# Two attentions with their row maxima kept in half groups of 512 queries, the bf16 split of the maxima on GpSimd

## The chip, the core and the metric

The kernel is one program on one core of a Trainium2 chip. The metric is the device time of one execution in microseconds (us); lower is better. The core has five engines that run their own instruction streams and meet at semaphores: PE (TensorE, matmuls into PSUM), DVE (VectorE), ACT (ScalarE), POOL (GpSimd) and SP (SyncE, which here issues nearly all DMAs).

## The reference, cut to what matters

The reference is a chain of four layers over an input of 4 batches, 1024 tokens and 128 features: a layer with causal attention, a mixture of eight experts, a selective scan, and a layer with a gated attention. The change touches the two attentions and nothing else.

```
scores = einsum('bhqd,bhkd->bhqk', q, k) / sqrt(HD)
scores = where(causal, -inf, scores)
attn_w = softmax(scores, axis=-1)
attn = einsum('bhqk,bhkd->bhqd', attn_w, v)
...
l = where(key_mask[:, None, None, :], logits, -inf)
a = softmax(l, axis=-1)
return einsum('bhqk,bhkd->bqhd', a, v)
```

Both have 16 heads of 8 features. The first attention is causal. The second has no causal mask, but a few register queries that are computed under both token masks; the kernel treats these as 32 extra query columns per head, called "x".

## The kernel before, in words

Each attention works on 64 pairs of batch and head, in 16 groups of four heads (`GH`). The softmax needs the maximum of each row of scores before the exponentials, and scores are computed twice for that.

**Maxima.** For a block of 128 queries and up to 512 keys, PE computes scores with queries on the partitions (`pe_max`, L435, for the x columns L423; in the causal attention with small mask matmuls L443), for two heads at a time, into two of three PSUM banks `SA`. DVE reduces each bank to a column of maxima in `m_cat` (`dve_max`, L556). Such a pair of matmuls and its two reduces is called a unit here. A group has 24 units in the first attention (`NP1`; widths 128 to 512) and 33 in the second (all 512 wide, the last is x). A unit's first bank is free again when the reduce three banks back has read it.

**Rows of maxima.** When all units of a group are reduced, `dve_rows` joins the key halves into `m_col` (L562), PE transposes `m_col` into `SA[0]` (L412), DVE negates it out of PSUM (L565) and splits it into three bf16 parts in four dependent instructions (L569 to L576). SP then copies the parts with six DMAs (`sp_rows`, L382) to three extra rows of the group's query tile `QF`, below the 50 rows that hold the queries. The matmul of the second pass then subtracts the maximum by itself.

**Second pass.** `pe_scores` (L466, L458 for x) computes scores with keys on the partitions; ACT takes the exponential of two heads in one instruction (L528, L524 for x); `pe_values` (L497, L490 for x) multiplies by the values. One pass over the key blocks of a group, for the queries 0 to 511, then x, then 512 to 1023, is called a step. It has `NQ` places: 12 in the first attention, 17 in the second. At place n PE does values(n), then the units planned there, then scores(n + 2), then again units planned there. The wait for the rows stands ahead of a group's scores(0).

**The order.** A list `plan` spreads units of the next groups evenly over the places of a step: in step g first the units `LEAD` = 10 and later of group g + 1, then its `dve_rows`, then the first 10 units of group g + 2. Ahead of step 0 stand all units of group 0 and 10 of group 1, which is called the lead. DVE runs the same list.

**SP and POOL.** In each step `sp_step` issues in this order: the store of the first output half (and of x), the rows of the next group, a wait for the end of the step, the loads of the group three ahead (`sp_load`, L372 to L375), the store of the last output half. POOL copies the values of that later group (`pool_v`, L658), once a step has ended.

```
items = [(1, i) for i in range(LEAD, NP1)] + [None, (1, NP1), None] + [(2, i) for i in range(LEAD)]
for n, item in enumerate(items):
    if item:
        plan[n * 2 * NQ // len(items)].append(item)
```

Of the kernel before, what the change touches and what calls it, by code (L numbers as in the profile page):

```python
# [31 lines left out]
P = 128  # L32
# [35 lines left out]
def build(nc, a, out):  # L68
# [11 lines left out]
    with ExitStack() as ctx:  # L80
# [45 lines left out]
        m_cat = sb("m_cat", [P, 2, 40])  # L126
        m_col = sb("m_col", [P, P])
        m_neg = sb("m_neg", [40, 2, P])
        m_parts = sb("m_parts", [40, 3, 3, P], BF16)
# [139 lines left out]
        QW = GH * S + GH * XQ  # L269
# [14 lines left out]

        def q_cols(p, j, at, n):

            return QF[p][:, j * S + at:j * S + at + n]

        def x_cols(p, j):

            return QF[p][:, GH * S + j * XQ:GH * S + (j + 1) * XQ]

        def attention(tag, causal):
# [3 lines left out]
            s1 = []  # L297
            for pr in range(2):
                for qt in range(QT):
                    for half in range(2):  # L300
                        width = min(CH, P * (qt + 1) - CH * half) if causal else CH
                        if width > 0:
                            s1.append((pr, qt, half, width, causal and width == P * (qt + 1) - CH * half))
            if NX:
                s1.append(("x", None, None, CH, False))
# [23 lines left out]
            assert len(regular) % 2 == 0 and NU % 3 == 0  # L329
# [15 lines left out]
            LEAD = 10  # L345
            plan = [[] for _ in range(2 * NQ)]
            items = [(1, i) for i in range(LEAD, NP1)] + [None, (1, NP1), None] + [(2, i) for i in range(LEAD)]
            for n, item in enumerate(items):
                if item:
                    plan[n * 2 * NQ // len(items)].append(item)  # L350

            sems = {k: sem(f"{tag}_{k}") for k in (
                "scores1", "x_half", "scores1_read", "m_ready", "m_turned", "m_chain", "m_split",
# [3 lines left out]
            m_rows = [sem(f"{tag}_m_rows{p}") for p in range(NB)]  # L357
# [3 lines left out]
            NM = 32 + NX  # L361
# [7 lines left out]
            def sp_load(sp, gi, p):  # L369
                for j in range(GH):  # L370
                    r = RT * (j % 2)
                    sp.dma_start(KP[p][r:r + HR, j // 2, :], scratch_k[gi * GH + j, :, :]).then_inc(loaded[p], 16)  # L372
                    sp.dma_start(q_cols(p, j, 0, S)[r:r + HR, :], scratch_q[gi * GH + j, :, :]).then_inc(loaded[p], 16)
# [4 lines left out]
            def sp_rows(sp, gi, p):  # L378
                sp.wait_ge(sems["m_split"], gi + 1)
                for t in range(3):  # L380
                    for r in (HR + t, RT + HR + t):
                        sp.dma_start(QF[p][r:r + 1, 0:NM * P], m_parts[0:NM, p, t, :]).then_inc(m_rows[p], 16)  # L382
# [20 lines left out]

            def pe_max(pe, gi, p, k, i):

                base = gi * (NU + 1)
                if i == 0:
                    pe.wait_ge(loaded[p], k * LOAD)
                if i == NP1:
                    pe.wait_ge(sems["scores1_read"], base + NU - 1)  # L410
                    pe.wait_ge(sems["m_ready"], gi + 1)
                    nc.tensor.transpose(SA[0][:, 0:P], m_col[:, :], w["ident"][:, :]).then_inc(sems["m_turned"], 1)  # L412
                    return
                pr, qt, half, width, diag = s1[i]
                if pr == "x":
                    pe.wait_ge(s_xrows[p], 16 * GH)
                    pe.wait_ge(sems["scores1_read"], base + 1 + 2 * i - 1)
                    for first in range(2):
                        for half in range(2):
                            par = half if first else 1 - half  # L420
                            rows = slice(RT * par, RT * par + HR)
                            for j in (par, par + 2):
                                mm = nc.tensor.matmul(SA[(2 * i + half) % 3][32 * j:32 * j + XQ, :], x_cols(p, j)[rows, :],  # L423
# [6 lines left out]
                for par in range(2):  # L430
                    u = 2 * i + par
                    pe.wait_ge(sems["scores1_read"], base + 1 + max(0, u - 2))
                    rows = slice(RT * par, RT * par + HR)
                    dst = SA[u % 3]
                    mm = nc.tensor.matmul(dst[:, 0:width], q_cols(p, 2 * pr + par, qt * P, P)[rows, :],  # L435
                                          KP[p][rows, pr, half * CH:half * CH + width], start=True, stop=not diag)
                if diag:
                    for part in range(2):
                        for par in range(2):
                            dst = SA[(2 * i + par) % 3]  # L440
                            rows = slice(RT * par, RT * par + RT)
                            at = width - P + 64 * part
                            mm = nc.tensor.matmul(dst[:, at:width], w["ident_h"][rows, part, :], w["mask_qk_h"][rows, part, 64 * part:P],  # L443
# [57 lines left out]
            def pe_step(pe, gi, p, k, ahead):  # L501

                def maxima(items):
                    for d, i in items:
                        if d <= ahead:
                            pe_max(pe, gi + d, (p + d) % NB, k + (p + d) // NB, i)

# [36 lines left out]
            def dve_max(dve, gi, p, i):  # L544
                if i == NP1:
                    dve_rows(dve, gi, p)
                    return
                dve.wait_ge(sems["scores1"], gi * NP1 + i + 1)
                pr, qt, half, width, _ = s1[i]
                for par in range(2):  # L550
                    if pr == "x":
                        dst = m_cat[:, par, 32:33]
                    else:
                        at = QT * (2 * pr + par) + qt
                        dst = m_cat[:, half, at:at + 1]
                    nc.vector.tensor_reduce(dst, SA[(2 * i + par) % 3][:, 0:width], AX.X,  # L556
# [1322 lines left out]
```

## Time and profile before

| | us |
|---|---|
| median of 3 runs | 2851.88 (2848.68 to 2852.79) |
| profiled execution, its own time | 2851.15 |
| its span, first to last instruction | 2849.4 |
| first attention: first reduce to last output copy | 124.64 to 639.29 |
| second attention: first reduce to last output copy | 2011.86 to 2773.55 |
| DVE busy over the span | 2097.7 (74%) |
| PE busy over the span | 2129.3 (75%) |
| ACT busy over the span | 1532.7 (54%) |

The profiled execution lies 0.73 us below the median, and 1.75 us of it lie outside its span. Shares over the whole span mix stages: the layers between the attentions have other limits and are not touched. What counts is what each engine does inside the two attention stages.

### The profile page before, as it was taken

Reading aid. Unit: us, or ns where it says so; the run is one execution under the profiler, and the core shown is the slowest. Engines: PE = TensorE matmul, PEld = TensorE weight load, DVE = VectorE, ACT = ScalarE, POOL = GpSimd, SP = SyncE. Lnnn points to the kernel's source line nnn. Section 1 sums busy time; section 2 is a strip of 40 time slices with the busy share of each in tenths; the row PEclk is TensorE's granted clock in tenths of the full one; section 3 lists DMA queues with packets and bytes.
Section 4 is the critical chain, followed back from the end, with each engine's and each line's share of the span. In section 5 each row is a group of like instructions: output and inputs, shape, how many; then the busy total and the mean of one; then the engine's idle time right before and its main releaser. Section 6 shows DMA issues by size and latency. Waiting matters only on the chain. (4 is left out here: it accounts for less than half of the span.)

```text
span 2849.4 us, 37244 instructions
## 1 busy us (share of the span) xinstructions
PE 2129.3 (75%) x13695; PEld 776.3 (27%) x13695; DVE 2097.7 (74%) x3322; ACT 1532.7 (54%) x2156; POOL 529.9 (19%) x407
## 2 busy tenths in 40 slices
PE   5478888886787847466666666666699999999984
PEld 2233333332232447122222122222122222222222
DVE  3578888856768325497697796796789999999933
ACT  4336666673443425354554444544067777777784
POOL 0100000002324054264063162262100000000000
PEclk8679999998898868699799799898589999999996
DMA  4531111103000012000100101001100110101003
GB/s 120 142 115 45 52 49 42 56 27 94 0 0 0 0 55 61 18 0 0 45 0 17 28 0 41 3 1 44 43 21 26 40 37 26 37 26 41 25 17 90
DMA packets 101101, 105.76 MB, mean 37 GB/s; under 512 B 28408, under 2 KB 72792, under 8 KB 100576
## 3 DMA queue, kind: packets, MB, share of 16 engines
q1 hardware_dynamic: 98880, 99.27, 12.0%
q0 software_dynamic: 2048, 4.20, 0.5%
q8 instruction: 107, 1.75, 0.3%
q14 instruction: 66, 0.54, 0.1%
HBM read 49.25 MB, written 52.56 MB: 36 GB/s over the span
## 5 line engine op out<-in xcount | busy, mean ns | idle before, releaser
L556 DVE TENSOR_REDUCE m_cat<-ps 128x1 f32<-128x512 f32 (+3 forms) x1824 | 1037.2, 628 | 118.1 <-PE ps L435 49.2
L528 ACT ACTIVATE work<-ps 128x1024 f32<-128x1024 f32 (+3 forms) x896 | 786.5, 932 | 436.6 <-PE ps L466 262.6
L435 PE MATMUL ps<-work 50*128 50x512 bf16 (+3 forms) x1792 | 539.1, 380 | 165.0 <-DVE m_cat L556 80.9
L497 PE MATMUL ps<-work 128*32 128x512 f32 (+3 forms) x3584 | 440.3, 563 | 0.9 <-ACT work L528 0.5
L1655 POOL TENSOR_TENSOR work<-work 128x1024 f32<-128x1024 f32 x128 | 301.2, 2353 | 427.5 <-DVE work L1608 410.0
L1608 DVE TENSOR_TENSOR_SCAN work<-ps,work 128x512 f32<-128x512 f32 x256 | 315.5, 1250 | 19.0 <-ACT ps L1510 5.0
L435 PEld LDWEIGHTS ps<-work 50*128 50x128 bf16 x1792 | 139.0, 93 | 694.3 <-DVE m_cat L556 575.0
L466 PE MATMUL ps<-work 53*128 53x512 bf16 (+3 forms) x1792 | 297.3, 359 | 15.7 <-ACT work L528 9.4
L1427 PE MATMUL ps<-work,w_ident 128*128 128x512 f32 x512 | 255.0, 621 | 71.2 <-POOL work L1655 70.8
L1510 ACT ACTIVATE ps<-work,a_neg 128x512 f32<-128x512 f32 x256 | 176.4, 692 | 94.3 <-DVE work L1608 85.5
L658 POOL COPY work<-v_tok 128x256 f32<-128x256 f32 x32 | 12.6, 400 | 1070.2 <-PE ps L497 1070.2
L1420 PE MATMUL ps<-bc_parts,w_bc_sel 96*128 96x512 bf16 x256 | 83.3, 409 | 129.9 <-ACT work L1516 66.2
L1597 DVE TENSOR_TENSOR work<-work,ps 128x1024 f32<-128x1024 f32 x128 | 149.0, 1206 | 5.1 <-PE ps L1420 5.1
L184 ACT ACTIVATE work<-ps 128x512 f32<-128x512 f32 x72 | 43.0, 597 | 198.1 <-PE ps L172 198.1
L1427 PEld LDWEIGHTS ps<-work,w_ident 128*128 128x128 f32 x512 | 93.7, 194 | 200.1 <-POOL work L1655 127.8
L1516 ACT COPY work<-ps 128x1024 f32<-128x1024 f32 x64 | 64.8, 1012 | 150.8 <-PE ps L1420 150.8
L201 DVE TENSOR_TENSOR work<-ps,work 128x512 f32<-128x512 f32 x64 | 44.3, 692 | 131.1 <-ACT work L195 131.1
L466 PEld LDWEIGHTS ps<-work 53*128 53x128 bf16 x1792 | 93.4, 95 | 125.3 <-ACT work L528 90.3
L172 PE MATMUL ps<-work,w_centre_w 128*128 128x512 f32 x128 | 85.7, 807 | 51.7 <-DVE work L820 13.6
L955 ACT ACTIVATE work<-ps,w_cols 128x512 f32<-128x512 f32 x64 | 44.0, 687 | 107.5 <-PE ps L917 107.5
L443 PE MATMUL ps<-w_mask_qk_h,w_ident_h 64*128 64x128 bf16 (+1 forms) x1024 | 97.8, 212 | 0.0
L917 PE MATMUL ps<-work,w_w_x 128*128 128x512 f32 x128 | 73.8, 659 | 31.4 <-DVE work L996 31.4
(250 smaller groups left out, 2465.7 us busy)
## 6 DMA issues: line engine op xcount, KB each, us to landing
scratch_o<-work SPq DMA_DIRECT2D x64, 256.0 KB, 2.1
work<-scratch_k SPq DMA_DIRECT2D x128, 100.0 KB
work<-scratch_q SPq DMA_DIRECT2D x128, 100.0 KB
scratch_q<-work SPq DMA_DIRECT2D x96, 128.0 KB, 2.4
scratch_k<-work SPq DMA_DIRECT2D x96, 128.0 KB, 2.4
w_W<-in_W SPq DMA_DIRECT2D x2, 2048.0 KB
work<-scratch_o SPq DMA_DIRECT2D x16, 256.0 KB, 5.3
v_tok<-scratch_o SPq DMA_DIRECT2D x16, 256.0 KB, 5.7
```

Source lines behind the costliest of these rows:

```text
L172: nc.tensor.matmul(centred[c], w["centre_w"][:, :], src[c], start=True, stop=True).then_inc(s["centred"], 1)
L435: mm = nc.tensor.matmul(dst[:, 0:width], q_cols(p, 2 * pr + par, qt * P, P)[rows, :], KP[p][rows, pr, half * CH:half * CH + width], start= ...
L443: mm = nc.tensor.matmul(dst[:, at:width], w["ident_h"][rows, part, :], w["mask_qk_h"][rows, part, 64 * part:P], start=False, stop=part == 1)
L466: mm = nc.tensor.matmul(SB[pr][:, par, off:CH], KP[p][rows, pr, kc * P:(kc + 1) * P], q_cols(p, 2 * pr + par, qh * CH + off, CH - off)[row ...
L497: mm = nc.tensor.matmul(OB[32 * j:32 * j + 32, off:CH], VP[p][:, kc, j, :], src, start=(kc == 0), stop=(kc == lastk[qh]))
L528: nc.scalar.activation(EB[slot_at[n]][pr][:, :, off:CH], SB[pr][:, :, off:CH], ACT.Exp, scale=SCALE).then_inc(sems["exp_done"], 1)
L556: nc.vector.tensor_reduce(dst, SA[(2 * i + par) % 3][:, 0:width], AX.X, ALU.max).then_inc(sems["scores1_read"], 1)
L1427: mm = nc.tensor.matmul(ps[:, 4 + 2 * i + c, :], w["ident"][:, :], HC[i][:, c * CH:(c + 1) * CH], start=(k == 0), stop=(k == DS - 1))
L1510: nc.scalar.activation(DA[h], DL[i][:, h * CH:(h + 1) * CH], ACT.Exp, scale=a_neg[:, i * DS + k:i * DS + k + 1]).then_inc(cs["da"], 1)
L1597: nc.vector.tensor_tensor(DBU[i], DU[i], b_rows, ALU.mult).then_inc(cs["dbu"], 1)
L1608: nc.vector.tensor_tensor_scan(hs[:, part], DA[h], DBU[i][:, part], hs[:, CH - 1:CH] if h else 0.0, ALU.mult, ALU.add).then_inc(cs["half"], 1)
L1655: nc.gpsimd.tensor_tensor(HC[i], HS[k % 2][i], CR[k % 2], ALU.mult).then_inc(cs["hc"], 1)
```

## The change

A group's maxima are made in two half groups. The list of units is sorted by query half: first all units of the queries 0 to 511 (in the second attention with x at their end), then those of 512 to 1023. Each half has its own `m_cat` columns, its own `m_col` maximum, its own transposition, its own 16 or 17 rows and its own six DMAs and semaphore; scores wait for their half only. The four instructions of the bf16 split go from DVE to POOL (`pool_split`). The transposition gets a place of its own in the round of three banks, behind the first unit of the next half, and the read from PSUM (`dve_turned`) follows that unit's reduces. The plan goes by costs: `LEAD` becomes 29 units in the first attention and 26 in the second, and counts from the first unit of a group on; each unit goes to the place where its share of the cost falls due. The query tile is laid out in halves, and so the query load writes two runs of 512 columns for each row.

```
+            for qh in range(2):
+                for pr in range(2):
+                    for qt in range(qh * QT // 2, (qh + 1) * QT // 2):
...
+            cost1 = [2 * (u[3] + 70) for u in s1]
+            cost2 = [200 if u[0] == "x" else CH - u[2] + 70 for u in s2]
+            SPARE = 9600
+            begin = sum(cost2[:s2.index((1, 0, 0, False))]) / sum(cost2)
+            lead_cost = max(sum(cost1[:NI[0]]), sum(cost1) * (1 - begin)) + SPARE
+            LEAD = next(n for n in range(2 * NP1) if sum((cost1 + cost1)[:n]) >= lead_cost)
...
             def sp_step(sp, gi, p, rows, load):
+                sp_rows(sp, gi, p, 1)
                 for o in range(NO - 1):
                     sp_store(sp, gi, o)
                 if rows:
-                    sp_rows(sp, gi + 1, (p + 1) % NB)
+                    sp_rows(sp, gi + 1, (p + 1) % NB, 0)
...
+                if i == 1 and gi > 0:
+                    pe_turn(pe, gi - 1, 1)
+                if i == NI[0] + 1:
+                    pe_turn(pe, gi, 0)
...
             def pe_scores(pe, gi, p, k, n):
-                if n == 0:
-                    pe.wait_ge(m_rows[p], k * MROWS)
                 qh, kc, off, diag = s2[n]
+                if kc == 0:
+                    pe.wait_ge(m_rows[qh][p], k * MROWS)
...
+                if at == 0 and gi + qh > 0:
+                    dve_turned(dve, gi - 1 + qh, 1 - qh)
+                if at == NI[qh] - 1:
+                    dve.wait_ge(sems["scores1_read"], gi * NU + 2 * i + 2)
+                    nc.vector.tensor_tensor(m_col[:, 0:NM[qh]], m_cat[:, qh, 0, 0:NM[qh]], m_cat[:, qh, 1, 0:NM[qh]],
+                                            ALU.max).then_inc(sems["m_ready"], 1)
...
+            def pool_split(pool, gi, p, qh):
+
+                k = 3 * (2 * gi + qh)
+                pool.wait_ge(sems["m_read"], 2 * gi + qh + 1)
+                nc.gpsimd.tensor_copy(m_parts[:, qh, p, 0, :], m_neg[:, qh, 0, :]).then_inc(sems["m_chain"], 1)
+                pool.wait_ge(sems["m_chain"], k + 1)
+                nc.gpsimd.tensor_tensor(m_neg[:, qh, 1, :], m_neg[:, qh, 0, :], m_parts[:, qh, p, 0, :],
+                                        ALU.subtract).then_inc(sems["m_chain"], 1)
...
+                    for g in range(GROUPS):
+                        t["pool_split"](pool, g, g % NB, 0)
+                        if 0 < g <= GROUPS - NB:
+                            pool.wait_ge(sems["pv_done"], g * NQ)
+                            pool_v(pool, g + NB - 1, (g - 1) % NB)
+                        t["pool_split"](pool, g, g % NB, 1)
```

On DVE in the second attention, one group before:

```order
L556 TENSOR_REDUCE m_cat<-ps 128x1 x66
L562 TENSOR_TENSOR m_col<-m_cat 128x33
L565 TENSOR_SCALAR m_neg<-ps 40x128
L569 CAST m_parts<-m_neg 40x128
L571 TENSOR_TENSOR m_neg<-m_neg,m_parts 40x128
L574 CAST m_parts<-m_neg 40x128
L576 TENSOR_TENSOR m_parts<-m_neg,m_parts 40x128
```

and now (L607 is the reduce, L613 the joining into `m_col`, L618 the read from PSUM):

```order
L607 TENSOR_REDUCE m_cat<-ps 128x1 x32
L613 TENSOR_TENSOR m_col<-m_cat 128x17
L607 TENSOR_REDUCE m_cat<-ps 128x1 x2
L618 TENSOR_SCALAR m_neg<-ps 20x128
L607 TENSOR_REDUCE m_cat<-ps 128x1 x30
L613 TENSOR_TENSOR m_col<-m_cat 128x16
L607 TENSOR_REDUCE m_cat<-ps 128x1 x2
L618 TENSOR_SCALAR m_neg<-ps 20x128
```

The four instructions of the split have left DVE, the joining and the read stand there twice, and a unit's two reduces stand between them.

On PE in the second attention, from the transposition of a first half (L455) to the next group's scores(0), which is the last row and reads that half's rows (L487 is a unit, L517 scores, L548 values):

```order
L455 MATMUL ps<-w_ident,m_col 128x128
L487 MATMUL ps<-work 128x512 x2
L517 MATMUL ps<-work 128x512 x4
L487 MATMUL ps<-work 128x512 x2
L548 MATMUL ps<-work 32x512 x4
L487 MATMUL ps<-work 128x512 x2
L517 MATMUL ps<-work 128x512 x4
L487 MATMUL ps<-work 128x512 x2
L548 MATMUL ps<-work 32x512 x4
L487 MATMUL ps<-work 128x512 x2
L517 MATMUL ps<-work 128x512 x4
```

Five units stand between the two. From the transposition of a second half to scores(9), which reads that half's rows, there are eight. Before, one transposition served the group, with seven units between it and the next group's scores(0).

On SP in the first attention, the end of a step and the start of the next, before (L391 stores an output half, L382 copies rows, L372 and L373 load keys and queries):

```order
L391 DMA scratch_o<-work 128x512
L382 DMA work<-m_parts 1x32x128 x6
L372 DMA work<-scratch_k 50x1024
L373 DMA work<-scratch_q 50x1024
L372 DMA work<-scratch_k 50x1024
L373 DMA work<-scratch_q 50x1024
L372 DMA work<-scratch_k 50x1024
L373 DMA work<-scratch_q 50x1024
L372 DMA work<-scratch_k 50x1024
L373 DMA work<-scratch_q 50x1024
L391 DMA scratch_o<-work 128x512 x2
L382 DMA work<-m_parts 1x32x128 x6
```

and now (L436, L427, L415 and L417 in the same roles):

```order
L427 DMA work<-m_parts 1x16x128 x6
L415 DMA work<-scratch_k 50x1024
L417 DMA work<-scratch_q 50x2x512
L415 DMA work<-scratch_k 50x1024
L417 DMA work<-scratch_q 50x2x512
L415 DMA work<-scratch_k 50x1024
L417 DMA work<-scratch_q 50x2x512
L415 DMA work<-scratch_k 50x1024
L417 DMA work<-scratch_q 50x2x512
L436 DMA scratch_o<-work 128x512
L427 DMA work<-m_parts 1x16x128 x6
L436 DMA scratch_o<-work 128x512
```

The rows of a group's second half stand behind the eight loads and the last store of the step before.

## Rows read from the trace of the kernel before

**Rows 1.** Page, part 1: busy us, share, instructions of an engine.

```profile
PE 2129.3 (75%) x13695; PEld 776.3 (27%) x13695; DVE 2097.7 (74%) x3322; ACT 1532.7 (54%) x2156; POOL 529.9 (19%) x407
```

**Rows 2.** Two stretches: length; PE, PEld, DVE, ACT, POOL busy; clock, DMA share, GB/s.

```profile
300.00:400.00 100.00, 88.37 (x1048) 35.97 (x1043) 85.00 (x181) 64.64 (x87) 1.20 (x3) 1.00 0.15 46
...
2300.00:2400.00 100.00, 92.16 (x792) 23.33 (x789) 95.99 (x164) 74.55 (x81) 0.96 (x3) 1.00 0.14 41
```

**Rows 3.** DVE in order of time, second attention, one group's end: start, length.

```profile
2330.24 1.29 DVE L556 TENSOR_REDUCE m_cat<-ps 128x1 f32<-128x512 f32 x2 [0.49 <-PE ps L423]
2331.57 0.20 DVE L562 TENSOR_TENSOR m_col<-m_cat 128x33 f32<-128x33 f32 x1
2332.25 0.28 DVE L565 TENSOR_SCALAR m_neg<-ps 40x128 f32<-40x128 f32 x1 [0.48 <-PE ps L412]
...
2333.39 0.28 DVE L576 TENSOR_TENSOR m_parts<-m_neg,m_parts 40x128 bf16<-40x128 f32 x1
2334.36 39.71 DVE L556 TENSOR_REDUCE m_cat<-ps 128x1 f32<-128x512 f32 x64 [0.69 <-PE ps L435]
```

**Rows 4.** ACT's output copies, second attention, steps 1, 14 and 15, first half.

```profile
2143.62 0.58 ACT L541 COPY work<-ps 128x512 f32<-128x512 f32 x1 [0.71 <-PE ps L497]
...
2719.76 0.59 ACT L541 COPY work<-ps 128x512 f32<-128x512 f32 x1 [0.71 <-PE ps L497]
...
2756.02 0.58 ACT L541 COPY work<-ps 128x512 f32<-128x512 f32 x1
```

**Rows 5.** DVE in order of time, the lead of the second attention.

```profile
2011.86 44.41 DVE L556 TENSOR_REDUCE m_cat<-ps 128x1 f32<-128x512 f32 x64 [7.99 <-PE ps L435]
...
2060.66 13.79 DVE L556 TENSOR_REDUCE m_cat<-ps 128x1 f32<-128x512 f32 x20
```

**Rows 6.** POOL, groups by line and shape: busy us, mean ns.

```profile
L1655 POOL TENSOR_TENSOR work<-work 128x1024 f32<-128x1024 f32 x128 | 301.2, 2353 | 427.5 <-DVE work L1608 410.0 <-ACT work L1516 10.5
L1024 POOL TENSOR_TENSOR work<-work 128x512 f32<-128x512 f32 x28 | 46.4, 1656 | 159.6 <-DVE work L996 159.6
L1330 POOL COPY work<-work 128x132 f32 x39 | 11.7, 300 | 0.0
```

**Rows 7.** SP's row copies: 33 rows, second attention, last group; 32 rows, first.

```profile
2732.57 4.74 SPq L382 DMA_DIRECT2D work<-m_parts  x6
...
342.82 3.69 SPq L382 DMA_DIRECT2D work<-m_parts  x6
```

**Rows 8.** PE's wait for the rows in Rows 7's first line, order of time.

```profile
2738.67 0.10 PEld L466 LDWEIGHTS ps<-work 53*128 53x128 bf16 x2 [0.90 <-DMA work<-m_parts]
```

**Rows 9.** The stretch of one row copy, first attention (columns of Rows 2).

```profile
342.70:351.40 8.70, 7.56 (x114) 3.73 (x114) 6.64 (x16) 4.37 (x9) 0.00 (x0) 1.00 0.04 8
```

**Rows 10.** DVE in order of time, lead of the first attention, group 1's units.

```profile
157.08 0.47 DVE L556 TENSOR_REDUCE m_cat<-ps 128x1 f32<-128x128 f32 x2
...
168.12 1.02 DVE L556 TENSOR_REDUCE m_cat<-ps 128x1 f32<-128x384 f32 x2 [0.15 <-PE ps L443]
```

**Rows 11.** ACT's output copies, first attention, steps 0, 14 and 15.

```profile
182.62 0.59 ACT L541 COPY work<-ps 128x512 f32<-128x512 f32 x1
...
601.76 0.59 ACT L541 COPY work<-ps 128x512 f32<-128x512 f32 x1
...
626.17 0.59 ACT L541 COPY work<-ps 128x512 f32<-128x512 f32 x1
```

**Rows 12.** DVE in order of time, first attention, behind a group's rows.

```profile
343.45 0.49 DVE L556 TENSOR_REDUCE m_cat<-ps 128x1 f32<-128x128 f32 x2 [0.65 <-PE ps L443]
344.75 0.76 DVE L556 TENSOR_REDUCE m_cat<-ps 128x1 f32<-128x256 f32 x2 [0.81 <-PE ps L443]
```

**Rows 13.** SP and PE, first attention: step's loads, last store, then scores(4).

```profile
321.60 0.30 SPq L372 DMA_DIRECT2D work<-scratch_k  x1
...
324.57 8.70 SPq L391 DMA_DIRECT2D scratch_o<-work  x2
...
329.86 0.38 PE L466 MATMUL ps<-work 53*128 53x512 bf16 x1
```

More of the change, by code:

```diff
@@ L268, in build @@
         NB = 3
-        QW = GH * S + GH * XQ
+        QW = 2 * GH * (CH + XQ)
         RT = 64
@@ L283, in build, with q_halves @@
         assert 2 * S * 7 >= NB * QW
+        Q_HALF = (0, GH * CH + GH * XQ)
         def q_cols(p, j, at, n):
-            return QF[p][:, j * S + at:j * S + at + n]
+            at = Q_HALF[at // CH] + j * CH + at % CH
+            return QF[p][:, at:at + n]
         def x_cols(p, j):
-            return QF[p][:, GH * S + j * XQ:GH * S + (j + 1) * XQ]
+            return QF[p][:, GH * CH + j * XQ:GH * CH + (j + 1) * XQ]
+        def q_halves(p, j):
+            return QF[p][:, 0:2 * Q_HALF[1]].rearrange("p (h n) -> p h n", h=2)[:, :, j * CH:(j + 1) * CH]
         def attention(tag, causal):
             NX = 0 if causal else 1
[L297 to L305, printed above, removed]
+            s1, NI = [], []
+            for qh in range(2):
+                for pr in range(2):
+                    for qt in range(qh * QT // 2, (qh + 1) * QT // 2):
+                        for half in range(2):
+                            width = min(CH, P * (qt + 1) - CH * half) if causal else CH
+                            if width > 0:
+                                s1.append((pr, qt, half, width, causal and width == P * (qt + 1) - CH * half))
+                if NX and qh == 0:
+                    s1.append(("x", None, None, CH, False))
+                NI.append(len(s1) - sum(NI))
             NP1 = len(s1)
@@ L328, in attention @@
             NEX = ex_at[-1] + 2
-            assert len(regular) % 2 == 0 and NU % 3 == 0
+            assert len(regular) % 2 == 0
             def after_scores(n, pr):
@@ L356, in attention @@
             s_xrows = [sem(f"{tag}_xrows{p}") for p in range(NB)]
-            m_rows = [sem(f"{tag}_m_rows{p}") for p in range(NB)]
+            m_rows = [[sem(f"{tag}_m_rows{qh}{p}") for p in range(NB)] for qh in range(2)]
             o_stored = [sem(f"{tag}_o_stored{q}") for q in range(NO)]
@@ L422, in pe_max @@
                             for j in (par, par + 2):
-                                mm = nc.tensor.matmul(SA[(2 * i + half) % 3][32 * j:32 * j + XQ, :], x_cols(p, j)[rows, :],
+                                mm = nc.tensor.matmul(dst2[half][32 * j:32 * j + XQ, :], x_cols(p, j)[rows, :],
                                                       KP[p][rows, j // 2, half * CH:(half + 1) * CH], start=True, stop=True)
@@ L439, in pe_max @@
                         for par in range(2):
-                            dst = SA[(2 * i + par) % 3]
                             rows = slice(RT * par, RT * par + RT)
                             at = width - P + 64 * part
-                            mm = nc.tensor.matmul(dst[:, at:width], w["ident_h"][rows, part, :], w["mask_qk_h"][rows, part, 64 * part:P],
+                            mm = nc.tensor.matmul(dst2[par][:, at:width], w["ident_h"][rows, part, :], w["mask_qk_h"][rows, part, 64 * part:P],
                                                   start=False, stop=part == 1)
@@ L506, in maxima @@
                             pe_max(pe, gi + d, (p + d) % NB, k + (p + d) // NB, i)
+                        elif gi + d == GROUPS and i == 0:
+                            pe_turn(pe, GROUPS - 1, 1)
                 for n in range(NQ):
@@ L626, in _ @@
                 def _(pe):
-                    for i in range(NP1 + 1):
-                        t["pe_max"](pe, 0, 0, 1, i)
                     for i in range(LEAD):
-                        t["pe_max"](pe, 1, 1, 1, i)
+                        t["pe_max"](pe, i // NP1, i // NP1, 1, i % NP1)
                     for n in range(2):
@@ L645, in _ @@
                     nc.vector.memset(KP[0], 1.0).then_inc(s_init[0], 1)
-                    dve.sem_inc(sems["scores1_read"], 1)
-                    for i in range(NP1 + 1):
-                        t["dve_max"](dve, 0, 0, i)
                     for i in range(LEAD):
-                        t["dve_max"](dve, 1, 1, i)
+                        t["dve_max"](dve, i // NP1, i % NP1)
                     for g in range(GROUPS):
-                        t["dve_step"](dve, g, g % NB, ahead[g])
+                        t["dve_step"](dve, g, ahead[g])
                 def pool_v(pool, gi, p):
```

121 lines of the change are left out of this document (65 added, 56 removed).

## The prediction

> **What bounds the kernel now.** I read the page first, then the stretches, then DVE, PE, ACT and SP in order of time inside one group of either attention. Over the span no engine stands out [rows 1], but inside the attentions one does. In a stretch of the second, DVE is busy 95.99 of 100 us, PE 92.16, ACT 74.55; in the first DVE 85.00, PE 88.37, ACT 64.64 [rows 2].
>
> The second attention is held by DVE. Its group ends as [rows 3] show: the x unit with 0.49 us of waiting, the joining, 0.48 of waiting for the transposition, the read, the split in four instructions from 2332.53 to 2333.67, which is 1.14 us, then 0.69 of waiting, and 64 reduces without a gap: 39.71 us, 0.62 each. 66 reduces are 40.95 us, the rest 3.37, together 44.3. ACT's copies say the same: 13 steps from 2143.62 to 2719.76 are 44.32 us each [rows 4].
>
> The first attention is held by no engine alone. A step takes (601.76 - 182.62) / 14 = 29.94 us [rows 11], its reduces about 24 of them. Behind a group's rows DVE waits 0.65 and 0.81 us for PE [rows 12], and elsewhere in shorter pieces for mask matmuls.
>
> **The change, part by part, second attention.**
>
> *Lead.* It shrinks from 43 units to 26. Its 64 reduces took 44.41 us [rows 5], 0.694 each, so 17 units less are 23.6 us. From the end of these reduces, 2056.27, to the next group's first, 2060.66 [rows 5], lie x's two reduces (1.39) and 3.0 us of waits, joining, read and split; without the split and the wait for the transposition the new lead keeps 1.8 of them. Step 0 starts 24.8 us earlier: **-24.8**.
>
> *Steps.* The 17 units come back in the last steps (below), so a step has 33 units as before. Off DVE go the split (1.14), the wait for the transposition (0.48) and the wait behind the split (0.69). Joining (0.24 with its gap) and read (0.33) now stand there twice. The read falls behind a unit's reduces, 1.24 us, so the transposition no longer shows; but the unit behind it cannot get its second bank before the last reduce, and its matmul takes longer than the read: 0.25 us idle, estimated from the 0.48 of a transposition's round trip. New rest: 0.49 + 2 x (0.24 + 0.33 + 0.25) = 2.13, a step is 43.1: -1.24 us, times 14 **-17.4**.
>
> *Rows that come late.* The wait for a half's rows stands on PE, with units queued behind it and DVE waiting for those. From the end of the joining: the next unit's reduces and the read end at 1.56. POOL's four instructions of 128 columns are bounded by [rows 6]: a copy of 132 columns is 0.30, two inputs cost 2.3 to 3.2 ns a column, so 0.4 to 0.5; with 0.3 for their waits 1.8. Split done at 3.4. Six copies took 4.74 us for 33 rows and 3.69 for 32 [rows 7]; 17 is odd as 33 is and half as long, and I take 4.2, bounds 2.0 (the 0.33 of a load's issue, [rows 13], first line 0.30) and 4.74. Landing: the last copy's issue ended at 2737.31, PE started at 2738.67 [rows 8], 1.36 later. Rows there at 9.0. PE asks for them behind five units, when DVE has done the read, three and a half units and its 0.25 gap: about 6.5. PE stands 2.5 us; DVE has about half a microsecond of work in hand, so it loses 2.0 a step, bounds 0 and 3.5. 15 groups: **+30**. Second halves have eight units of room, some 10.2 us, against 8.5 for copies of 16 rows: nothing, and 0.3 a step at the most, if POOL takes a microsecond more and the copies 4.74.
>
> How a copy is spread over DMA engines I see in no row. The Trainium skill, "DMA: Bandwidth & Descriptors", section "Why a DMA increments its semaphore by 16 and not by 1", says that a copy runs on the largest number of engines up to 16 that divides its row count on both sides; 17 rows would go to one engine, 32 to sixteen. By [rows 9] 192 packets took 0.04 x 16 x 8.70 = 5.6 us of engine time, 29 ns each, so 17 one after the other take 0.49, and 0.45 more than the one or two packets of a spread copy; on the last landing, 15 times, that is +6.8 us, and the sum would be 2830. No run here shows it yet; the sum goes without it.
>
> *End.* Copy to copy from step 14 to 15 took 36.26 us [rows 4], as few units were left. Now half of step 14 keeps 16 units, 21.2 us, and step 15 starts with 7 units and a read, 9.5 us, then ACT alone, 11.5: 42.2, **+5.9**.
>
> Second attention: -24.8 - 17.4 + 30 + 5.9 = **-6.3**.
>
> **First attention.**
>
> *Lead.* 34 units become 29. The ten units of group 1 took from 157.08 to 169.14 [rows 10], 1.2 each: **-6.0**.
>
> *Steps.* The old rest behind a group is 0.23 + 0.48 + 0.28 + 1.14 + 0.65 + 0.81 = 3.59 [rows 3, 12], the new one two joinings and reads, 1.12, and two gaps at narrow units, taken at 0.4: 1.92. That is -1.7 a step, 14 times **-23.8**. Bounds: 0, if DVE's time only turns into waits for PE, and -2.5, if both gaps go.
>
> *Rows behind the loads.* SP issues a second half's rows behind eight loads and the last store: free at 324.9, 3.3 us after the step's end [rows 13]. POOL, which waits for the same end and first copies the values, is done with its split at about 2.5 and so adds nothing. Six copies 3.7, landing 1.36: 8.4. PE reached scores(4), the first to need them, 8.3 us after the step's end, and with smaller gaps it would come sooner. One unit of work is in hand on DVE there. I take 0.5 us a step, bounds 0 and 2.2: **+7**.
>
> *End.* Units now fill three quarters of step 14 instead of half, so four places run at DVE's pace instead of ACT's: about 10 for 8.5 us, **+1.5**. The query loads in two runs of 1 KB issue as often and finish before the rows: 0.
>
> First attention: **-21.3**. Elsewhere nothing changes.
>
> Sum: 2851.15 - 6.3 - 21.3 = **2823.5 us**, against the profiled execution, 0.73 below the median of 2851.88.
>
> **The rivals.**
>
> *The rows are in time.* If the copies of 17 rows issue in 2.0 us, rows land at 6.8 and the loss goes: 2823.5 - 30 = 2793.5. For it speaks that copies of other shapes issue in 0.3 us; against it that every row copy of the trace took 0.6 or more.
>
> *The first attention gives its gain back.* There PE was the busier engine [rows 2], and two transpositions make PE wait for DVE twice a step. If steps stay at 29.94, the stage gives 4.5: 2851.15 - 6.3 - 4.5 = 2840.
>
> *Slower: PE waits for rows in both.* If copies take 4.74 and POOL 2.8, the rows of a first half land at 10.5, DVE loses 3.5 to 4 us a step, second attention +20 to +24; and if the rows in the first attention wait out the loads, PE stands 2.2 a step and the stage gives +2.5. Sum about 2877. It decides from 2.3 us of loss per step in the second attention, if the first gives nothing, and from 3.8, if it gives its 21. For it speaks that the room falls from seven units behind the read to five from the transposition, and that one copy was already waited for, 0.90 us [rows 8].
>
> *The packets of 17 rows run one after the other* on one engine: as priced from [rows 9] every last landing is 0.45 us later, which gives 2830. Against it speaks nothing, for it no row either, since no copy of the trace has 17 rows.
>
> **How the numbers follow.** Forecast 0.42, rows in time 0.17, gain given back 0.15, slower 0.16, one engine 0.10. The range of 8 in 10 goes from 2793, where half of the second case is left out, to 2862, which leaves out most of the slower one. A measurement of this kernel tells about 0.2%, 5.7 us, from no change. Faster than 2846: the forecast nearly whole, rows in time, one engine, and most of the given-back case, 0.75. Within: 0.09, from the edges of the last and of the slower case. Slower 0.16.
>
> **What would show it.** Right: DVE's groups of the second attention hold two reads and no split; a wait on DMA for the row parts stands ahead of a group's scores(0), about 2.5 us, 15 times, and none ahead of scores(9); steps of about 45.1 us there and 28.7 in the first attention; the second attention's first exponential 24 to 25 us earlier after its first reduce. Wrong: no DMA wait (rows in time), or steps of 29.9 in the first attention, or waits of 4 us and more.

## The result: slower by 2.3%, and the profile after

The changed kernel takes 2918.16 us (median of four runs, 2910.31 to 2921.75), the kernel before 2852.07 beside it: ratio 1.023, 95% interval 1.0208 to 1.0253. The forecast was 2823.5 with a range up to 2862, so the time lies outside it, and the change went the other way. The profiled execution of the changed kernel took 2910.31 us, with a span of 2908.5.

The first part of its page, which answers to [rows 1], shows nothing alarming: all engines are about as busy as before, POOL with 89 us more.

```profile
PE 2143.1 (74%) x13727; PEld 773.1 (27%) x13727; DVE 2081.5 (72%) x3258; ACT 1530.9 (53%) x2156; POOL 619.2 (21%) x663
```

ACT's output copies in order of time say in which stage it was lost. These answer to [rows 11] and [rows 4]: the first attention's steps 0, 13, 14 (first half) and its last copy, then the second attention's steps 1 and 14 and its last copy.

```profile
173.95 0.59 ACT L594 COPY work<-ps 128x512 f32<-128x512 f32 x1
...
620.23 0.59 ACT L594 COPY work<-ps 128x512 f32<-128x512 f32 x1
...
652.11 0.59 ACT L594 COPY work<-ps 128x512 f32<-128x512 f32 x1
...
694.12 0.59 ACT L594 COPY work<-ps 128x512 f32<-128x512 f32 x1 [0.55 <-PE ps L548]
...
2175.36 0.59 ACT L594 COPY work<-ps 128x512 f32<-128x512 f32 x1 [0.71 <-PE ps L548]
...
2771.68 0.59 ACT L594 COPY work<-ps 128x512 f32<-128x512 f32 x1 [0.71 <-PE ps L548]
...
2833.39 0.59 ACT L594 COPY work<-ps 128x512 f32<-128x512 f32 x1 [1.19 <-PE ps L548]
```

First attention: step 0's copy comes 8.7 us earlier (182.62 to 173.95). The stage's first reduce stands at 123.03 where it stood at 124.64, so 7.1 of these are the shorter lead, and 1.6 lie ahead of the stage. But a step takes (620.23 - 173.95) / 13 = 34.33 us, where it took 29.94, and the stage ends at 694.7 in place of 639.3: 55.4 us later. Second attention: its first reduce comes at 2068.49, and step 1's copy 106.87 us behind it, where before it was 2143.62 - 2011.86 = 131.76; 24.9 us gained. Its steps are (2771.68 - 2175.36) / 13 = 45.87 us for 44.32, and from step 14 to the end it takes 62.3 for 53.8. The sum is +3.8 us for the stage. So nearly all of the 59.1 us by which the span grew was lost in the first attention, which the prediction had 21.3 us faster.

Inside a step of it, look first at SP in order of time, from the step's end at about 329.8, beside [rows 13] and [rows 7]:

```profile
329.86 0.30 SPq L415 DMA_DIRECT2D work<-scratch_k  x1
330.20 0.82 SPq L417 DMA_DIRECT2D work<-scratch_q  x1
...
334.31 0.75 SPq L417 DMA_DIRECT2D work<-scratch_q  x1
335.10 0.48 SPq L436 DMA_DIRECT2D scratch_o<-work  x1
335.62 4.08 SPq L427 DMA_DIRECT2D work<-m_parts  x6
```

A query load occupies the queue 0.75 to 0.82 us, and the eight loads 5.2 us; before they took 3.0 [rows 13]. So the rows leave 5.8 us after the step's end, not 3.3, and the last is issued at 339.70. PE in order of time, at scores(4):

```profile
338.79 0.39 PE L487 MATMUL ps<-work 50*128 50x512 bf16 x2
340.89 1.03 PE L517 MATMUL ps<-work 53*128 53x512 bf16 x4 [1.71 <-DMA work<-m_parts]
```

PE asks 9.3 us after the step's end and gets the rows after 11.0. The view of waits from 200 to 600 us, some twelve steps, has it in each (sum, times, longest):

```profile
PE ps L517 <- DMA work<-m_parts: 22.5, 12, 2.8
```

Those are 1.9 us each, yet the step is 5.6 us longer than forecast. Two other views show the rest. Stretches of 2 us around this wait (length; PE, PEld, DVE, ACT, POOL busy; granted clock, DMA share, GB/s):

```profile
337.00:339.00 2.00, 1.42 (x17) 0.51 (x16) 1.60 (x5) 0.26 (x1) 0.70 (x2) 1.00 0.27 90
339.00:341.00 2.00, 0.29 (x4) 0.11 (x4) 1.29 (x2) 0.00 (x0) 0.70 (x2) 0.64 0.05 6
341.00:343.00 2.00, 2.00 (x20) 0.60 (x18) 0.00 (x0) 1.40 (x2) 0.00 (x0) 0.50 0.00 0
343.00:345.00 2.00, 1.83 (x10) 0.33 (x12) 1.08 (x3) 2.00 (x4) 0.00 (x0) 0.50 0.06 23
345.00:347.00 2.00, 2.00 (x18) 0.39 (x11) 1.07 (x3) 0.86 (x1) 0.00 (x0) 0.65 0.34 115
347.00:349.00 2.00, 1.99 (x16) 0.36 (x13) 1.98 (x4) 1.83 (x2) 0.00 (x0) 1.00 0.05 6
```

While PE waits for the rows, its granted clock falls from 1.00 to 0.50, which is 1.2 of 2.4 GHz, and it stays there until about 346.4, behind the wait some five and a half microseconds of full work. In the kernel before, every step of this stage, from 182.62 to 626.17, had 1.00 [rows 2, 9]; its lead, from 124 to 176, ran at 0.50. And DVE in order of time, at the step's border and at scores(4):

```profile
331.84 0.49 DVE L607 TENSOR_REDUCE m_cat<-ps 128x1 f32<-128x128 f32 x2 [1.68 <-PE ps L494]
333.16 0.76 DVE L607 TENSOR_REDUCE m_cat<-ps 128x1 f32<-128x256 f32 x2 [0.83 <-PE ps L494]
...
343.04 0.76 DVE L607 TENSOR_REDUCE m_cat<-ps 128x1 f32<-128x256 f32 x2 [2.52 <-PE ps L494]
```

The 2.52 stands behind the wait for the rows. The 1.68 at the border has no DMA in it: the plan by costs puts one unit behind place 10's values, none behind its scores(0) and none between place 11's values and its scores(1), so DVE runs dry. The same view in the second attention, over the x place and one half's end:

```profile
2225.30 7.48 DVE L607 TENSOR_REDUCE m_cat<-ps 128x1 f32<-128x512 f32 x12 [1.54 <-PE ps L487]
2233.27 1.29 DVE L607 TENSOR_REDUCE m_cat<-ps 128x1 f32<-128x512 f32 x2 [0.49 <-PE ps L477]
2234.59 0.18 DVE L613 TENSOR_TENSOR m_col<-m_cat 128x17 f32<-128x17 f32 x1
2234.69 1.28 DVE L607 TENSOR_REDUCE m_cat<-ps 128x1 f32<-128x512 f32 x2
2235.88 0.27 DVE L618 TENSOR_SCALAR m_neg<-ps 20x128 f32<-20x128 f32 x1
2236.45 6.28 DVE L607 TENSOR_REDUCE m_cat<-ps 128x1 f32<-128x512 f32 x10 [0.30 <-PE ps L487]
2243.73 1.29 DVE L607 TENSOR_REDUCE m_cat<-ps 128x1 f32<-128x512 f32 x2 [1.00 <-PE ps L487]
```

The 1.54 stands where x's place got no unit; the 1.00 is the forecast wait for a first half's rows (PE: 1.47 us ahead of scores(0) at 2242.86; from 2130 to 2730 each step has one such wait, 13 in all, and none ahead of scores(9)).

### The profile page after: what moved, and what is told of

It is laid out like the page before. It is cut to its first block and busy times, and to the rows that moved or that the text cites. A ratio compares the mean times of both kernels' runs of the same rounds, so it can differ in the third digit from the quotient of the medians.

```text
span 2908.5 us, 37750 instructions
## 1 busy us (share of the span) xinstructions
PE 2143.1 (74%) x13727; PEld 773.1 (27%) x13727; DVE 2081.5 (72%) x3258; ACT 1530.9 (53%) x2156; POOL 619.2 (21%) x663
## 5 line engine op out<-in xcount | busy, mean ns | idle before, releaser
L607 DVE TENSOR_REDUCE m_cat<-ps 128x1 f32<-128x512 f32 (+3 forms) x1824 | 1048.2, 629 | 231.7 <-PE ps L494 110.9
L487 PE MATMUL ps<-work 50*128 50x512 bf16 (+3 forms) x1792 | 510.4, 381 | 144.6 <-DVE m_cat L607 62.1
L548 PE MATMUL ps<-work 128*32 128x512 f32 (+3 forms) x3584 | 456.4, 583 | 0.7 <-ACT work L581 0.5
L517 PE MATMUL ps<-work 53*128 53x512 bf16 (+3 forms) x1792 | 307.3, 375 | 78.5 <-DMA work<-m_parts 49.2
L1483 PE MATMUL ps<-work,w_ident 128*128 128x512 f32 x512 | 261.7, 637 | 69.2 <-POOL work L1711 69.1
L487 PEld LDWEIGHTS ps<-work 50*128 50x128 bf16 x1792 | 131.6, 94 | 677.1 <-DVE m_cat L607 513.5
L625 POOL CAST m_parts<-m_neg 20x128 bf16<-20x128 f32 x64 | 18.1, 283 | 771.0 <-DVE m_neg L618 771.0
L517 PEld LDWEIGHTS ps<-work 53*128 53x128 bf16 x1792 | 92.3, 96 | 167.3 <-ACT work L581 82.4
L548 PEld LDWEIGHTS ps<-work 128*32 128x32 f32 x3584 | 72.4, 110 | 109.7 <-issue 86.3
```

The lines of the kernel that those rows point to most:

```text
L487: mm = nc.tensor.matmul(dst2[par][:, 0:width], q_cols(p, 2 * pr + par, qt * P, P)[rows, :], KP[p][rows, pr, half * CH:half * CH + width], ...
L517: mm = nc.tensor.matmul(SB[pr][:, par, off:CH], KP[p][rows, pr, kc * P:(kc + 1) * P], q_cols(p, 2 * pr + par, qh * CH + off, CH - off)[row ...
L548: mm = nc.tensor.matmul(OB[32 * j:32 * j + 32, off:CH], VP[p][:, kc, j, :], src, start=(kc == 0), stop=(kc == lastk[qh]))
L607: nc.vector.tensor_reduce(dst, SA[bank_at(gi, i, par) % 3][:, 0:width], AX.X, ALU.max).then_inc(sems["scores1_read"], 1)
L1483: mm = nc.tensor.matmul(ps[:, 4 + 2 * i + c, :], w["ident"][:, :], HC[i][:, c * CH:(c + 1) * CH], start=(k == 0), stop=(k == DS - 1))
```

## The experiments

All times have the kernel before beside them on the same chip. The theory going in was that the second half's rows come late because they stand behind the loads in SP's queue, and that this and what it drags along costs the first attention its gain. The rivals were the new order of the units, GpSimd's wait, the shorter lead, and a price of the clock.

**rows_first**

```
             def sp_step(sp, gi, p, rows, load):
-                sp_rows(sp, gi, p, 1)
+                if not causal or gi == 0:
+                    sp_rows(sp, gi, p, 1)
...
                     sp_rows(sp, gi + 1, (p + 1) % NB, 0)
+                    if causal:
+                        sp_rows(sp, gi + 1, (p + 1) % NB, 1)
...
                         t["pool_split"](pool, g, g % NB, 0)
+                        if causal:
+                            t["pool_split"](pool, g, g % NB, 1)
                         if 0 < g <= GROUPS - NB:
...
-                        t["pool_split"](pool, g, g % NB, 1)
+                        if not causal:
+                            t["pool_split"](pool, g, g % NB, 1)
```

> Edit: in the first attention alone, SP copies the next group's second-half rows ahead of its wait for the step's end and the eight loads, and GpSimd splits that half ahead of its own wait for the step's end. Theory A (the rows come late and PE's wait costs only what it shows, DVE's idle 2.4 us there): first-attention step 34.3 -> about 32.0 us, whole 2918 -> about 2883 (15 x 2.3 less). Theory B (the wait also throws the rest of the step out of pace, the narrow units at the step's border included): step 28.7 to 29.9, whole 2835 to 2850. Theory C (the new order of the units alone makes the step long, PE only finds the rows late because it is waiting anyway): step stays above 33.5, whole above 2905. In all three PE's wait for rows in the first attention is gone.

2866.94 us, ratio 1.0062 (1.0045 to 1.0079). SP in order of time at a step's end, and the stretch of one step:

```profile
317.26 3.66 SPq L427 DMA_DIRECT2D work<-m_parts  x6
320.96 0.51 SPq L415 DMA_DIRECT2D work<-scratch_k  x1
```
```profile
299.42:330.17 30.75, 26.00 (x322) 10.79 (x322) 24.81 (x52) 18.91 (x27) 3.19 (x9) 1.00 0.15 47
```

The rows leave ahead of the loads, PE's wait for them is gone, the clock is 1.00, and a step is 30.77 us over 14 steps: 3.56 less. That is more than the wait shows (theory A, 2.3) and less than theory B's 4.4 at the least. DVE's 1.68 and 0.83 at the border are still there, unchanged, so they do not come from the rows.

**sp_only, pool_only, lead32**: which wait makes the rows late. sp_only keeps the two edits of `sp_step` alone, pool_only those of GpSimd alone; lead32 is the changed kernel with one line more:

```
+            LEAD = 32 if causal else LEAD
             plan = [[] for _ in range(2 * NQ)]
```

> Edit: in the first attention, SP copies the next group's second-half rows ahead of its wait for the step's end and of the loads, as in rows_first, but GpSimd still splits that half behind its own wait for the step's end. The rows then leave 2.0 us after the step's end (0.4 copy of v and 1.6 split) in place of 5.8, take 4.1 us to issue and 1.3 to land, and are there some 7.5 us after it, against 9.3 to 9.6 at which PE asks. If SP's order is the cause: as rows_first, step 30.8, whole 2867 within 5 us. If both waits are needed: step 32 or more, whole above 2885.

> Edit: in the first attention alone, GpSimd splits a group's second half ahead of its wait for the step's end; SP still issues the eight loads ahead of the row copies. If SP's queue is what makes the rows late, nothing changes: step 34.3, whole 2918 within 6 us, rows issued right after the loads as before. If GpSimd's wait is what makes them late, PE's wait falls below 0.5 us a step and the whole below 2890.

> Edit: the changed kernel with a lead of 32 units in place of 29 in the first attention, nothing else. The second half's maxima are then joined three units (some 3 us) earlier against PE's wait of 2 to 3 us. If the lead was cut too far, that wait is gone and the whole is about 2870. If the rows are late because they stand behind the step's end and the loads in SP's queue, an earlier joining moves nothing: rows issued 5.7 us after the step's end as before, step 34.3 within 0.5, whole 2915 to 2930.

sp_only: 2862.90, ratio 1.0051 (1.0035 to 1.0068), with a step of (602.70 - 172.00) / 14 = 30.76. pool_only: 2921.45, ratio 1.0254 (1.0237 to 1.0271). lead32: 2935.90, ratio 1.0297 (1.028 to 1.0314). SP in order of time for the three, in this order: first load of a step (which waits for the step's end) and the rows; for sp_only the rows and then the load.

```profile
316.27 4.40 SPq L427 DMA_DIRECT2D work<-m_parts  x6
320.72 0.51 SPq L415 DMA_DIRECT2D work<-scratch_k  x1
```
```profile
332.31 0.30 SPq L415 DMA_DIRECT2D work<-scratch_k  x1
...
338.07 3.72 SPq L427 DMA_DIRECT2D work<-m_parts  x6
```
```profile
338.57 0.30 SPq L416 DMA_DIRECT2D work<-scratch_k  x1
...
344.34 3.73 SPq L428 DMA_DIRECT2D work<-m_parts  x6
```

In pool_only and lead32 the rows leave 5.76 and 5.77 us after the first load, as in the change (335.62 - 329.86 = 5.76), though in pool_only the split was done 1.5 us before the step's end and in lead32 the maxima were joined 7.5 us before it, at 331.08. Of the three, SP's order is the cause; GpSimd's wait and the lead move nothing. lead32 is even slower than expected, 18 us above the change: from 200 to 600 its waits for rows are 2.7 us each (29.6 in 11) in place of 1.9, and by the plan's formula four of a step's 24 spots for units (two at each place) stay empty in place of three. What each of the two costs is not shown.

**even_plan**

```
-                plan[slot].append(divmod(LEAD + n, NP1))
+                plan[n * 2 * NQ // NP1].append(divmod(LEAD + n, NP1))
```

> Edit: leads as in the change, but the units are dealt out evenly by count over the places of a step, not by cost. Theory P (places left without a unit make DVE dry: one idle of 1.54 us behind the x place in the second attention, 1.7 + 0.8 at the step's border in the first): second attention 45.6 -> about 44.2 us a step (21 us off), first 34.3 -> about 32.5 (27 off), whole about 2870. Rival (those idles only mark time that the wait for rows or ACT takes anyway): steps stay at 45.6 and 34.3 within 0.3, whole 2905 to 2922.

2859.30, ratio 1.0032 (1.0023 to 1.0042). The second attention's step falls from 45.87 to (2724.85 - 2111.63) / 14 = 43.80, below the 44.32 of the kernel before; the idle of 1.54 is gone, and the one behind scores(0) shrinks from 1.00 to 0.74. The first attention's step falls to (600.86 - 174.76) / 13 = 32.78, while PE's wait for the rows grows to 37.1 us in 13 waits from 200 to 600: part of what the plan gives is lost again to the rows. Theory P holds, with a larger gain in the second attention than it said (43.80 for 44.2) and a smaller one in the first (32.78 for 32.5).

**lead28**: the changed kernel with one line more.

```
+            LEAD = LEAD if causal else 28
             plan = [[] for _ in range(2 * NQ)]
```

> Edit: lead of the second attention 28 units in place of 26, nothing else. The rows of the first half are joined two places (about 2.6 us) earlier, against a wait of 1.5 us. Theory R (the wait costs what it shows): PE's wait for rows in the second attention is gone, step 45.6 -> about 44.5, whole 2918 - 15 x 1.1 + 2.8 = about 2904. Rival (DVE makes up for the wait in the places behind): step stays at 45.6, whole 2918 + 2.8 = about 2921.

2900.27, ratio 1.0179 (1.0162 to 1.0196); the second attention's step is (2764.42 - 2141.18) / 14 = 44.52. Theory R: two units more of lead remove the wait for first-half rows, and 15 waits cost some 18 us.

**filler**: ten matmuls whose result is overwritten, in the place of PE's wait.

```
+                if kc == 0 and causal and qh == 1:
+                    wait_count(pe, sems["exp_done"], gi, NEX, after_scores(n, 0))
+                    for at in range(10):
+                        nc.tensor.matmul(SB[0][:, 0, :], KP[p][0:HR, 0, 0:P], KP[p][0:HR, 0, 0:CH], start=True, stop=True)
                 if kc == 0:
                     pe.wait_ge(m_rows[qh][p], k * MROWS)
```

> Edit: the changed kernel with ten matmuls of 512 columns more in the first attention, issued by PE into the bank of scores(4) just ahead of its wait for the second half's rows, and overwritten there; they add work and take nothing away. The rows come as late as before. Theory K (part of the wait's price is TensorE's clock: the granted clock is 0.50 for some 6 us from the wait on, and the scores and values behind it take twice as long): the granted clock over the first attention rises from 0.89 to 0.97 or more, step 34.3 -> about 33.0, whole 2918 -> about 2898. Rival (the wait alone costs, the clock is of no account): step 34.3 or, with matmuls that outlast the wait, up to 35.3; whole 2918 to 2935.

2917.19, ratio 1.0235 (1.022 to 1.0251): as a whole no gain, as the rival said, and the clock from 200 to 600 is 0.96, a little under the 0.97 of theory K. But the steps fall into two kinds, and that shows that the clock has a price. Three neighbouring steps, columns as above:

```profile
315.06:347.95 32.89, 28.08 (x332) 11.65 (x332) 24.88 (x52) 18.91 (x27) 3.14 (x9) 1.00 0.14 43
347.95:382.45 34.50, 30.21 (x332) 12.18 (x332) 24.80 (x52) 18.91 (x27) 3.14 (x9) 0.93 0.14 43
382.45:417.59 35.14, 30.31 (x332) 11.88 (x332) 24.98 (x53) 18.91 (x27) 3.14 (x9) 0.93 0.13 41
```

The same 332 matmuls on PE, the same wait filled by work; at clock 1.00 the step is 32.89 to 32.93 (7 of 14 steps), at 0.92 or 0.93 it is 34.36 to 35.14 (the other 7). One fall reaches into two steps here: from about 377.5 to 387.7 the clock is 0.50, and the two steps around it take 69.64 us, 3.86 more than two at 1.00, of which a wait for rows that is left in the second explains 0.65 at the most. So ten microseconds at 0.50 cost 3.2 us or more.

What filler does not measure is the wait itself. Its ten matmuls last 2.1 us at clock 1.00, no wait for rows is left behind them in the steps that kept the clock, and 30.75 (a step of rows_first) and 2.1 are the 32.89: the step shows the length of the matmuls. It bounds the wait at 2.1 in those steps. A step of the change, at 0.89 to 0.91 in most, is 1.4 longer than that, so the clock costs it at least this much; with the 1.9 that PE waits on average it is 1.7. Filling the wait keeps the clock in half of the steps only, so it is no remedy.

**combo, combo28**: rows_first and even_plan together; combo28 has `LEAD` 28 in the second attention as well.

> Edit: rows_first and even_plan together, leads as in the change. If the late rows (with what they drag behind them) and the places without a unit are separate causes, their gains add: 2918 - 51 - 59 = 2808, first-attention step 30.8 - 1.5 = about 29.2, second 43.8. If the even plan's gain in the first attention was only a shorter wait for rows (one cause seen twice), the first-attention step stays at 30.8 and the whole is about 2835. If something else in the change holds the first attention back, the step stays at 29.9 or above, and the whole above 2822.

> Edit: combo with a lead of 28 units in the second attention. In even_plan DVE is idle 0.74 us behind scores(0), where PE waits for the first half's rows. Theory R: that goes, step 43.8 -> about 43.1, whole combo - 15 x 0.7 + 2.8 = combo - 8. Rival (DVE would have been idle there without the rows): step stays, whole combo + 3.

combo: 2793.34, ratio 0.9808 (0.9792 to 0.9824). combo28: 2791.36, ratio 0.9797 (0.9784 to 0.9811). Both are faster than the kernel before, by 1.9 and 2.0%. The gains add and more: a step of the first attention is (564.62 - 172.21) / 14 = 28.03. Two of them:

```profile
255.91:283.81 27.90, 25.86 (x323) 10.56 (x322) 24.78 (x53) 18.91 (x27) 3.13 (x9) 1.00 0.17 52
283.81:313.25 29.44, 27.54 (x323) 10.76 (x322) 24.79 (x53) 18.92 (x28) 3.12 (x9) 0.94 0.15 49
```

Where the clock fell, a step is again 1.54 us longer with the same work. combo28's step in the second attention is (2650.82 - 2040.64) / 14 = 43.58 for combo's 43.80: 0.2 gained where 0.7 was expected. The totals differ by 2 us with overlapping intervals, so neither of the two theories of combo28 is borne out.

**dve_split**: combo with the four split instructions put behind DVE's read and `pool_split` left out.

```
                 nc.vector.tensor_scalar(m_neg[:, qh, 0, :], SA[turn_at(gi, qh) % 3][0:20, 0:P], -1.0, None,
                                         ALU.mult).then_inc(sems["m_read"], 1)
+                nc.vector.tensor_copy(m_parts[:, qh, p, 0, :], m_neg[:, qh, 0, :]).then_inc(sems["m_chain"], 1)
...
+                nc.vector.tensor_tensor(m_parts[:, qh, p, 2, :], m_neg[:, qh, 1, :], m_parts[:, qh, p, 1, :],
+                                        ALU.subtract).then_inc(sems["m_split"], 1)
```

> Edit: combo with the bf16 split done by DVE again, behind its read of each half, GpSimd left out of it. The term that the prediction took for the move (four instructions of 0.22 to 0.28 us on the bound engine for each half, about 1.1 us): two halves a step, 2.2 us in each attention, combo + 15 x 2.2 x 2 = combo + 66 if DVE bounds both; combo + 33 if it bounds the second alone; combo within 5 if neither.

2866.53, ratio 1.005 (1.0034 to 1.0065): 73 us above combo, so GpSimd's part of the change is worth having. The even share per stage was wrong. The second attention's step is (2731.15 - 2098.58) / 14 = 45.18, 1.38 above combo, not 2.2. DVE in order of time shows why:

```profile
2315.92 0.27 DVE L621 TENSOR_SCALAR m_neg<-ps 20x128 f32<-20x128 f32 x1
2316.22 0.21 DVE L625 CAST m_parts<-m_neg 20x128 bf16<-20x128 f32 x1
...
2317.03 0.28 DVE L632 TENSOR_TENSOR m_parts<-m_neg,m_parts 20x128 bf16<-20x128 f32 x1
2317.24 18.63 DVE L610 TENSOR_REDUCE m_cat<-ps 128x1 f32<-128x512 f32 x30
```

The split fills the 0.30 us for which DVE otherwise waits behind the read, so at clock 1.00, where a step takes 44.94, it costs 0.57 a half; three of the 14 steps take 46.08, at 0.96. In the first attention it is (616.86 - 176.26) / 14 = 31.47, 3.44 above combo; the granted clock of its 14 steps is 0.87 to 0.94, though PE waits for no rows from 200 to 600, so there the clock is part of the price again.

## Why the prediction was wrong, step by step

**Three steps failed in the first attention's sum, and one in the second's.**

1. *"The query loads in two runs of 1 KB issue as often and finish before the rows: 0."* They issue as often, but each holds SP's queue 0.8 us for 0.33, so the rows leave at 5.8 us behind the step's end, not 3.3. The forecast loss of 0.5 a step had a bound of 2.2, and the wait itself keeps to it: PE waits **1.9** on average, and filler bounds it at 2.1. With loads as short as before the rows would be there at 8.6 (11.0 less the 2.5 by which they leave later), ahead of PE, which asks at 9.3. No run has the loads in their old shape, so this is worked out and not shown; that the rows stand behind the loads is what rows_first and sp_only show.

2. *No term for the clock.* A wait on PE was priced at its length. This one also halves the clock for the scores and values behind it: of the 34.33 - 30.77 = 3.56 us a step that go with the wait, **1.4 to 1.7** are left for that. The prediction read a clock of 1.00 in every stretch that it shows, and took it as given. The Trainium skill, "TensorE: Matmul & The Clock Gate", section "HAM oscillation — how this bites in real kernels", says that where matmuls wait for a DMA between batches of work, the clock can fall to half at every such wait, and that this is paid each time. By that rule the wait had a second price; the rows of 339 to 347 us agree with it, at a wait of 1.71 us, where the example of the Trainium skill has some 3 to 5.

3. *"two gaps at narrow units, taken at 0.4"*. The plan by costs was read only where rows are waited for. It leaves three of a step's 24 spots for units empty in the first attention, and both spots of x in the second. With the rows in time the even plan takes the step from 30.77 to 28.03, **2.7**.

The three make 34.33 - 28.03 = 6.3 us a step; the split between the first two is only bounded as said, and the third depends on the order in which the edits are taken, as it gives 1.55 alone. With all three away the step is 28.03, where 28.7 was forecast: no further cause of that size is needed. The changed kernel has one step that shows the first two without an edit: the last loads stand at the end of step 12, and from step 13's copy to step 14's it is 652.11 - 620.23 = 31.88, 2.4 less than the mean, with no wait for rows in it; up to about 622.9 the clock is still at the 0.50 that step 13's wait left, then it is 1.00. The lead of the first attention gave 7.1 us for 6.0.

**Second attention.** The lead came as forecast (-24.9 for -24.8). The row chain was nearly right: GpSimd's split took 1.6 us for 1.8, six copies of 17 rows 3.7 for 4.2, landing 1.29 for 1.36, rows there 8.1 us after the joining's end for 9.0, PE asking at 6.6 for 6.5. So PE waited 1.47 where 2.5 was said, and DVE lost 1.00 for 2.0. In its place came the empty place of x, 1.54, which no term held: 45.1 - 1.0 + 1.54 = 45.6, as measured for eleven of the 13 steps; the other two took 47.2, at a clock of 0.96. The end cost 8.5 for 5.9, and in the first attention 5.1 for 1.5: both were sized too small. In the first attention's end PE stands once more for rows, 2.71 us ahead of 678.12, where it stood 1.19 before: SP issues the last group's second half at 672.21, behind the store of step 14. No term held that.

**The rivals.** The slower one gave the right sign by the wrong place: it decided by the second attention, with losses of 3.5 us a step and more, where 1.0 came, and held the first attention at +2.5, where +55.4 came. Its wait of 2.2 us a step there was nearly met by the 1.9; it too lacked the clock and the empty spots. *Rows in time* and *the gain given back* did not happen. *17 rows on one engine* was priced at 0.45 us a landing. From the last issue's end to PE's start it is 1.29 us for 17 rows (2241.57 to 2242.86) and 1.19 for 16 (339.70 to 340.89), so at most 0.1. Its mechanism is there all the same: in the trace the 17 packets of such a copy start one after the other, most of them 14 ns apart, over 0.25 us (the last copy's from 2242.21 on), while of a copy of 16 rows some start within 1 or 2 ns of each other, and all of the last copy's within 0.14 (from 340.36 on). The Trainium skill, "DMA: Bandwidth & Descriptors", section "Why a DMA increments its semaphore by 16 and not by 1", has 17 rows on one engine and 16 on sixteen; the packets agree with it, though they do not name their engines. The price was taken some four times too high: 29 ns a packet for 14, and one or two packets for a spread copy, which takes 0.14 us. It costs nothing that matters here.

## What to carry to other kernels

When a change lets a consumer ask earlier, follow its data through every queue on the way, and price each transfer that stands ahead of it in its new shape: here loads that had been hidden became 3.6 us of a step (34.33 for 30.77), the lower clock behind the wait included, by their place in the queue and, as worked out above, by two runs a row. Price a new wait on TensorE at its length and at what a lower clock can cost behind it, and look for it in the granted clock of short stretches. When a planner's rule changes, list the places that it leaves empty on the engine that sets the pace, not only those where the change means to act.

## What the runs showed of the hardware

A copy of two 1 KB runs for each of 50 rows held SP's queue 0.75 to 0.82 us where one 2 KB run a row took 0.33; the key load right behind, unchanged, took 0.50 for 0.33. In the second attention, where another load stands between the two, the key load took 0.34 to 0.35. So the shape of one transfer also lengthens its neighbour in the queue.

The clock does not follow the wait alone. In filler it fell at about 377.5 us, in a stretch in which PE was busy all the time, and half of the steps, with the same work, kept it. In combo, with no wait for rows there, it still fell once, at about 284, and in dve_split, with none from 200 to 600, in every step. In rows_first and sp_only, which take the wait away and leave the rest, every step had 1.00. What makes one step keep the clock and the next lose it stays open.
